# Graph products inside the edge counting, attention weights loaded ahead, and table lookups split over two products

### Which function is being tuned?

```python
# layer 0, graph convolution: degrees from the edges, then 3 rounds
out_deg = clip(segment_sum(ones, src), 1.0); in_deg = clip(segment_sum(ones, dst), 1.0)
for i in range(3):
    x = batchnorm(x) * gamma[i] + beta[i]
    h = x * out_deg ** -0.5
    agg = segment_sum(h[src], dst) * in_deg ** -0.5
    x = relu(agg @ W[i] + b[i])
# layer 1, graph attention: W1 is 512x1024, W2 is 1024x1024, Wfc is 1024x512
h = relu(gat_conv(x, src, dst, W1, a_src1, a_dst1, b1))   # projects x @ W, scores, attends over edges
h = relu(gat_conv(h, src, dst, W2, a_src2, a_dst2, b2))
y = h @ Wfc + bfc
# both layers, experts: the 4 (layer 0) or 2 (layer 1) best of 16 experts for each token
y = sum_e weight[t, e] * mlp_e(x[t])
```

### Which lines change?

It has three parts. (1) The first 7 of the 10 tiles' products of x and W in round 0 of the graph stage are issued in pieces after each window of the edge counting, in the four other banks; ScalarE copies them out unscaled, and VectorE scales them at the start of the graph stage. The sum of the counts by target is taken in three chunks, and its products with ones stand after the second and third aggregation rather than among the products with W. The last two windows of the out-degree are summed by VectorE in one operation. (2) W1, the first half of W2 and Wfc are loaded one stage earlier into memory of their own; the second half of W2 is still loaded as its stage begins, and the first tile does the products of the first half ahead of the wait for it. (3) In the routed loop the ring place is looked up in the middle of the up product and the expert after the first step of the down product.

```diff
...
 
-    FIFTH = NW // 5
-    zeros = ar.take(250, EC).bitcast(BF16)
+
+
+    SUMMED = [5, 10, 15, 20, 23]
+
+    spare = Arena(ar.whole, st.low_at, st.low_at + NCH)
+    zeros = spare.take(250, EC).bitcast(BF16)
     marks = ar.take(2 * GROUP * WIN * NT // 2, EC).bitcast(BF16).rearrange("p (u n) -> p u n", u=2 * GROUP)
-    parts = ar.take(NT * 5, TS).rearrange("p (t c) -> p t c", t=NT)
+    parts = spare.take(NT * 6, TS).rearrange("p (t c) -> p t c", t=NT)
     blank = ar.take(ROW)
     BANKS = 4
...
         def _(pe):
+            steps = [(t, k) for t in range(EARLY_TILES) for k in range(KT)]
+
+            def early_products(w):
+
+                for t, k in steps[w * len(steps) // NW:(w + 1) * len(steps) // NW]:
+                    if t == 0 and k == 0:
+                        pe.wait_ge(st.graph_w_loaded, 16)
+                        pe.wait_ge(x_ready, KT)
+                    if k == 0 and t >= 4:
+                        pe.wait_ge(st.early_placed, t - 3)
+                    last = pe.matmul(st.bank[BANKS + t % 4][0:TS, :], st.turned[:, k, t * TS:(t + 1) * TS],
+                                     st.graph_w[:, k, :], start=(k == 0), stop=(k == KT - 1))
+                    if k == KT - 1:
+                        last.then_inc(made, 1)
+
             pe.wait_ge(zeros_ready, 1)
...
         @block.scalar
         def _(act):
 
             for k in range(KT):
                 act.activation(st.turned[:, k, :], st.turned[:, k, :], ACT.Identity, scale=st.graph_scale[:, k:k + 1],
-                               bias=st.graph_shift[:, k:k + 1])
+                               bias=st.graph_shift[:, k:k + 1]).then_inc(x_ready, 1)
+            placed = 0
             for w in range(NW):
                 act.wait_ge(window_summed, w + 1)
                 act.copy(st.counts[:, :, w * WIN:(w + 1) * WIN],
                          st.bank[w % BANKS][0:TS, 0:WIN * NT].rearrange("p (n s) -> p s n", s=NT)).then_inc(counts_placed, 1)
-                if (w + 1) % FIFTH == 0:
-
+
+                while placed < EARLY_TILES and w * KT * EARLY_TILES // NW >= KT * (placed + 1):
+                    act.wait_ge(made, placed + 1)
+                    act.copy(st.early_h[placed], st.bank[BANKS + placed % 4][0:TS, :]).then_inc(st.early_placed, 1)
+                    placed += 1
+                if w + 1 in SUMMED:
+
+                    i = SUMMED.index(w + 1)
                     act.wait_ge(counts_placed, w + 1)
-                    c0, c1 = (w + 1 - FIFTH) * WIN, (w + 1) * WIN
+                    c0, c1 = SUMMED[i - 1] * WIN if i else 0, (w + 1) * WIN
                     for s in range(NT):
                         part = st.counts[:, s, c0:c1]
-                        act.activation(part, part, ACT.Copy, accum_out=parts[:, s, w // FIFTH:w // FIFTH + 1]
-                                       ).then_inc(part_summed, 1)
+                        act.activation(part, part, ACT.Copy, accum_out=parts[:, s, i:i + 1]).then_inc(part_summed, 1)
+            while placed < EARLY_TILES:
+                act.wait_ge(made, placed + 1)
+                act.copy(st.early_h[placed], st.bank[BANKS + placed % 4][0:TS, :]).then_inc(st.early_placed, 1)
+                placed += 1
 
...
 
     LAYERS = GNN_LAYERS
-    h = ar.take(NT * D, TS).rearrange("p (t d) -> p t d", t=NT)
+    h = st.early_h + [ar.take(D, TS) for _ in range(EARLY_TILES, NT)]
     agg = ar.take(4 * 512).rearrange("p (b n) -> p b n", b=4)
     w, w_loaded = st.graph_w, st.graph_w_loaded
     dst_row = ar.take(NODES)
...
     fc = [(f, c) for f in range(KT) for c in range(3)]
 
     fc_last = [(f, c) for c in range(3) for f in range(KT)]
+    SPREAD_AFTER = {1: (0, 1), 2: (2,)}
     TURN_AFTER = {5: (range(0, 4), 4), 9: (range(4, 8), 8), 11: (range(8, NT), 12)}
     ADD_AFTER = {6: range(0, 2), 7: range(2, 4), 10: range(4, 6), 11: range(6, NT)}
     with ExitStack() as ctx:
...
             dve.tensor_scalar(st.out_deg, st.out_deg, 1.0, None, ALU.max).then_inc(deg_ready, 1)
             dve.wait_ge(root_ready, 1)
             dve.reciprocal(src_norm, src_norm).then_inc(norm_ready, 1)
+            dve.wait_ge(norm_ready, 1)
+            for s in range(EARLY_TILES):
+                dve.tensor_scalar(h[s], h[s], src_norm[:, s:s + 1], None, ALU.mult).then_inc(early_scaled, 1)
+
             def stats_of(k, j):
                 c0, cn = CHUNKS[j]
                 dve.bn_stats(stats[:, k, 6 * j:6 * j + 6], X[:, k, c0:c0 + cn]).then_inc(stats_ready, 1)
...
                         last.then_inc(x_ready, 1)
                 if i == 0:
 
-                    dve.tensor_reduce(by_target, st.counts.rearrange("p s n -> p n s"), AX_X,
-                                      ALU.add).then_inc(targets_summed, 1)
+                    for c, (c0, cn) in enumerate(CHUNKS):
+                        dve.tensor_reduce(by_target[:, c0:c0 + cn], st.counts[:, :, c0:c0 + cn].rearrange("p s n -> p n s"),
+                                          AX_X, ALU.add).then_inc(targets_summed, 1)
                     for c, (c0, cn) in enumerate(CHUNKS):
                         dve.wait_ge(row_spread, c + 1)
-                        dve.tensor_scalar(dst_row[:, c0:c0 + cn], st.bank[4 + c][:, 0:cn], 1.0, None,
+                        dve.tensor_scalar(dst_row[:, c0:c0 + cn], st.bank[c][:, 0:cn], 1.0, None,
                                           ALU.max).then_inc(row_ready, 1)
                     for c, (c0, cn) in enumerate(CHUNKS):
                         dve.wait_ge(row_root, c + 1)
...
+                    if s >= 4 and i:
                         pe.wait_ge(h_ready, i * NT + s - 3)
                     for k in range(KT):
                         last = pe.matmul(st.bank[s % 4][0:TS, :], X[:, k, s * TS:(s + 1) * TS], w[:, k, :],
                                          start=(k == 0), stop=(k == KT - 1))
                     last.then_inc(h_made, 1)
-                    if i == 0 and s == NT - 3:
-                        pe.wait_ge(targets_summed, 1)
-                        for c, (c0, cn) in enumerate(CHUNKS):
-                            pe.matmul(st.bank[4 + c][:, 0:cn], st.ones[0:TS, :], by_target[:, c0:c0 + cn],
-                                      start=True, stop=True).then_inc(row_spread, 1)
-                if i == 0:
-                    pe.wait_ge(row_ready, 3)
                 pe.wait_ge(h_made, (i + 1) * NT)
                 pe.nop().then_inc(w_used, 1)
                 pe.wait_ge(h_ready, (i + 1) * NT)
+                if i == 0:
+                    pe.wait_ge(early_scaled, EARLY_TILES)
                 for n, (f, c) in enumerate(fc_last if i + 1 == LAYERS else fc):
                     c0, cn = CHUNKS[c]
                     if n >= 4:
                         pe.wait_ge(agg_scaled, i * 12 + n - 3)
                     for s in range(NT):
-                        last = pe.matmul(st.bank[4 + n % 4][:, 0:cn], h[:, s, f * P:(f + 1) * P],
+                        last = pe.matmul(st.bank[4 + n % 4][:, 0:cn], h[s][:, f * P:(f + 1) * P],
                                          st.counts[:, s, c0:c0 + cn], start=(s == 0), stop=(s == NT - 1))
                     last.then_inc(agg_ready, 1)
+                    if i == 0 and n in SPREAD_AFTER:
+
+                        for d in SPREAD_AFTER[n]:
+                            d0, dn = CHUNKS[d]
+                            pe.wait_ge(targets_summed, d + 1)
+                            pe.matmul(st.bank[d][:, 0:dn], st.ones[0:TS, :], by_target[:, d0:d0 + dn],
+                                      start=True, stop=True).then_inc(row_spread, 1)
...
                 if i:
                     act.wait_ge(moments_ready, i * KT)
                     act.activation(std, moments[:, :, 1], ACT.Sqrt, bias=st.eps).then_inc(std_ready, 1)
-                for s in range(NT):
+                for s in range(0 if i else EARLY_TILES, NT):
                     act.wait_ge(h_made, i * NT + s + 1)
-                    act.activation(h[:, s, :], st.bank[s % 4][0:TS, :], ACT.Copy,
+                    act.activation(h[s], st.bank[s % 4][0:TS, :], ACT.Copy,
                                    scale=src_norm[:, s:s + 1]).then_inc(h_ready, 1)
                 if i == 0:
...
+
+
+
+    ew = State()
+    ew.at = ar.at
+    flat = ar.take(KT * HEADS * HC)
+    ew.wide = flat.rearrange("p (k n) -> p k n", k=KT)
+    ew.linear = flat.rearrange("p (k n) -> p k n", k=2 * KT)
+    ew.loaded = [nc.alloc_semaphore(name=f"early_loaded{i}") for i in range(3)]
+
+    def load(i, to, rows):
+        return lambda sp: sp.dma_start(to, rows.rearrange("(k p) n -> p k n", p=P)).then_inc(ew.loaded[i], 16)
+
+    ew.load = [load(0, ew.wide, ins["L1_gnn_W1"]), load(1, ew.wide, ins["L1_gnn_W2"][0:KT * P, :]),
+               load(2, ew.linear, ins["L1_gnn_Wfc"])]
+    return ew
 
...
+                    w = ew.wide[:, k] if k < KT else late[:, k - KT]
+                    last = pe.matmul(st.bank[n % 4][0:TS, :], x, w[:, half * 512:(half + 1) * 512],
```

(118 more changed lines are left out.)

6 lines of the change are left out of this document (3 added, 3 removed).

### Where does the old version spend its time?

How to read it: one execution, slowest core, us unless ns; L and a number is a source line. 1 busy time by engine, 2 the same in 40 slices (tenths; PEclk the granted TensorE clock), 3 DMA queues, 4 the chain that set the end, 5 groups by cost and what they waited for, 6 DMA issues and landing times. The chain is left out here.

```text
span 2417.9 us, 26622 instructions
## 1 busy us (share of the span) xinstructions
PE 2183.7 (90%) x7344; PEld 1247.0 (52%) x7345; DVE 1001.3 (41%) x2721; ACT 511.2 (21%) x903; POOL 287.1 (12%) x317
## 2 busy tenths in 40 slices
PE   6998879999998988884998989979989989989997
PEld 3444434545455444443543468854468854535554
DVE  7957875302115522122033465512165412734543
ACT  1112221011103022222210144301154202301111
POOL 1200000000000044453210000000000010003333
PEclk9999999999999999997999999989999989999999
DMA  4003000000003257677001000020000010347774
GB/s 122 1 0 115 1 1 18 1 18 0 0 1 125 65 124 172 149 173 178 5 1 43 18 1 1 1 95 1 0 1 1 1 39 26 106 152 222 236 238 107
DMA packets 77185, 154.57 MB, mean 64 GB/s; under 512 B 10201, under 2 KB 21508, under 8 KB 77100
## 3 DMA queue, kind: packets, MB, share of 16 engines
q1 hardware_dynamic: 59436, 113.06, 14.1%
q0 software_dynamic: 17664, 40.43, 8.5%
HBM read 119.50 MB, written 36.18 MB: 64 GB/s over the span
## 5 line engine op out<-in xcount | busy, mean ns | idle before, releaser
L1849 PE MATMUL bank<-arena 125*125 125x257 f32 x1600 | 354.5, 382 | 4.7 <-DVE arena L1768 4.7
L1849 PEld LDWEIGHTS bank<-arena 125*125 125x125 f32 x1600 | 301.3, 188 | 60.1 <-DVE arena L1768 6.3
L2099 PE MATMUL bank<-arena 128*128 x832 | 257.5, 444 | 16.0 <-issue 8.8
L950 PE MATMUL bank<-arena 125*128 125x500 f32 (+1 forms) x720 | 253.0, 512 | 2.3 <-ACT arena L970 2.3
L1664 PE MATMUL bank<-arena 128*125 128x512 f32 x480 | 209.9, 597 | 8.9 <-DMA arena<-in_L_gnn_W 8.9
L478 PE MATMUL bank<-arena 128*125 128x512 f32 x480 | 213.7, 594 | 2.1 <-PEq L318 1.1
L2099 PEld LDWEIGHTS bank<-arena 128*128 128x128 f32 x832 | 152.0, 192 | 111.2 <-issue 61.3
L2119 PE MATMUL bank<-arena 128*128 x360 | 181.2, 611 | 25.0 <-issue 16.6
L950 PEld LDWEIGHTS bank<-arena 125*128 125x128 f32 x720 | 135.6, 189 | 120.1 <-issue 110.1
L2217 DVE TENSOR_TENSOR arena<-bank,arena 128x384 f32<-128x384 f32 (+1 forms) x104 | 51.7, 497 | 279.7 <-PE bank L2099 270.1
L1827 ACT ACTIVATE arena<-arena 125x625 f32<-125x625 f32 x160 | 134.5, 902 | 102.4 <-DVE arena L1768 102.2
(11 more groups left out here) (326 smaller groups left out, 2237.5 us busy)
## 6 DMA issues: line engine op xcount, KB each, us to landing
arena<-in_L_ffn_expert_w SPq DMA_DIRECT2D x16, 1536.0 KB
arena<-in_L_ffn_re_w SPq DMA_DIRECT2D x32, 512.0 KB, 8.2
arena<-in_L_ffn_expert_w SPq DMA_DIRECT2D x16, 768.0 KB
arena<-in_L_mix_Wqkv SPq DMA_DIRECT2D x6, 1024.0 KB, 16.3
arena<-in_L_ffn_expert_b SPq DMA_DIRECT2D x16, 384.0 KB
token_rows<-arena SPq DMA_DIRECT2D x2, 2500.0 KB
arena<-in_L_gnn_W SPq DMA_DIRECT2D x1, 4096.0 KB, 13.0
arena<-in_L_gnn_W SPq DMA_DIRECT2D x3, 1024.0 KB, 5.5
```

The costliest lines, as they stand in the source:

```text
L950: last = pe.matmul(st.bank[4 + n % 4][:, 0:cn], h[:, s, f * P:(f + 1) * P], st.counts[:, s, c0:c0 + cn], start=(s == 0), stop=(s == NT - 1))
L1849: return pe.matmul(st.bank[n % OUTS][0:TS, 0:ONCOL], prob[:, u % 2, s, j * TS:(j + 1) * TS], st.slots[:, head + 1, s, :], start=(s == 0), ...
L2099: last = pe.matmul(st.bank[UP[b][h]][:, 0:WP], xt[b][:, k, :], rt.ring[:, bass.ds(r, 1), k * W + h * WP:k * W + (h + 1) * WP].rearrange("p ...
```

### How long did it take before?

| | |
|---|---|
| time, median of 3 runs | 2422.84 us (2420.9 to 2426.71) |
| profiled execution: its own time / span | 2420.39 us / 2417.9 us |
| TensorE (PE) busy | 2183.7 us, 90% |
| VectorE (DVE) busy | 1001.3 us, 41% |
| ScalarE (ACT) busy | 511.2 us, 21% |
| granted TensorE clock, mean | 0.97 |

### Did it help?

The edit saved 2.2% of the run time.

The changed kernel takes 2370.76 us, median of 4 runs (2368.61 to 2371.32), against 2424.78 us for the kernel before in its runs beside it: a ratio of 0.9775, 95% interval 0.9757 to 0.9794, or 54.0 us less. The profiled execution took 2370.24 us, its span is 2368.2 us; before, the span was 2417.9 us.

What follows compares the result with a forecast made beforehand. The prediction took TensorE, busy 90% of the span, to set the end; gains of 28 us (attention weights), 17 us (graph products) and 11 us (lookups) sum to 56 us off 2423 us, giving 2367 us, range 2350 to 2388 us.

Steps and rivals of the forecast that it cites:

- The step from which all three were worked out: Whole kernel: TensorE, busy 90% of the span, sets the end, so each part is worth the TensorE idle time it removes.
- Attention weights: Attention stages: TensorE's waits for W1, W2 and Wfc, 30.7 us together, go, less 3 us for new small waits; gain 28 us.
- Graph products: Counting and graph stages: half of 25.7 us of moved products gained, with shorter out-degree tail and some waits; gain 17 us.
- Lookups: Routed loop: the double lookup's 16.6 us of stalls are hidden, but a faster loop meets the gathers; gain 11 us.
- The way to a slower kernel: Both lookup places stall, 43 us more; graph products gain nothing, attention loads give back half: 2451 us; chance of slower 0.03.

### Why was the prediction right?

**The main cause.** 33.1 of the 54.0 us come from loading the attention weights one stage ahead: with that part alone the kernel took 2390.19 us against 2423.29 us. The graph products amid the edge counting alone gave 13.8 us (2409.45 us), the split lookups alone 8.3 us (2415.0 us). The three sum to 55.2 us, against 54.0 us for the whole change, so in sum the parts hardly touch each other.

**The forecast.** 2367 us were predicted, with 2350 to 2388 us as the range; 2370.76 us were measured. That the total came within 4 us owes something to luck, as the sizes of all three terms were off, in both directions: 28, 17 and 11 us were forecast where 33.1, 13.8 and 8.3 us were measured. The step from which all three were worked out, that TensorE sets the end and each part is worth the idle time that it takes from TensorE, held for the attention loads only. In the counting stage TensorE's recorded waits for marks hardly fell, from 18.9 to 18.2 us, and the stage grew; in layer 0's routed loop the stalls that went were in large part replaced by waits for gathers.

**Attention weights: too small by 5 us.** TensorE had waited 8.9, 11.9 and 9.9 us for the three loads, and 3 us were set aside for new small waits. Of these 1.0 us came, ahead of W1's products; at the starts of the W2 and Wfc stages a wait of 1.0 us stood before as well. The first tile's products with W2's first half cover the load of the second half: loads of 2048 KB landed in a median of 8.4 us (all of W2, 4096 KB, took 13.0 us), and no wait of TensorE ends on it. What the term lacked is the granted clock after a wait. TensorE in the first 3.5 us of layer 1's first projection, before and after (busy us and records of PE first, granted clock third from the end):

```profile
1327.00:1330.50 3.50, 3.30 (x5) 1.49 (x6) 0.00 (x0) 0.00 (x0) 0.00 (x0) 0.57 0.32 131
```
```profile
1300.00:1303.50 3.50, 3.44 (x8) 1.60 (x9) 0.00 (x0) 0.00 (x0) 0.19 (x1) 1.00 0.23 88
```

After the wait of 8.9 us the products ran at a mean of 0.57 of 2.4 GHz: at 0.50, the lower level of 1.2 GHz, from 1327.2 to 1329.2 us, and at 1.00 from 1330.2 us on. Without the wait they run at 1.00 from the start, and the 160 records of this projection take 68.90 us where they took 70.31 us. By the Trainium skill, "TensorE: Matmul & The Clock Gate", section "What's actually happening", the chip sets this clock by how busy TensorE has recently been, and the two levels are all there is; the trace agrees, 0.50 and then 1.00. A long wait is thus paid twice. The first 16 records of products after the wait for Wfc took 8.41 us before and take 7.13 us after, 1.3 us more saved.

**Graph products: too large by 3 us.** The forecast took half of the 25.7 us of moved products as gained. Measured between the same points of both traces:

| stretch | before, us | after, us | change |
|---|---|---|---|
| first window to the end of the counting products | 142.8 | 156.9 | +14.1 |
| from there to the first graph product (tail of the out-degree) | 5.24 | 1.08 | -4.2 |
| products with W, to the first aggregation | 38.96 | 11.32 | -27.6 |
| aggregations of round 0, to the products of round 1 | 88.90 | 91.99 | +3.1 |

So 14.1 of the 25.7 us are paid again in the counting stage, and 11.6 us are gained, near the half that was taken. The reason is that VectorE and TensorE hold each other up through two buffers of marks: in the first 20 windows, whose bounds are known ahead, VectorE pauses only for a free buffer, and while TensorE does a piece of product none comes free. VectorE's idle time ahead of the marks rose from 23.5 to 36.5 us. A window grew from 5.05 to 5.66 us there, 20 times 0.61 us or 12.2 us, and the last piece, 1.88 us, stands behind the last window. In the last 5 windows, whose bounds VectorE reads as each begins, a window took 5.89 us before and 5.87 us after: VectorE stands idle 0.82 and 0.74 us ahead of the two groups of marks of a window before (327.25 and 330.16 us) and 0.85 and 0.74 us after (338.86 and 341.77 us), so the piece delays it no further there. That deeper buffers of marks would make the pieces free was not tried. The two smaller changes nearly cancel: the shorter tail, 4.2 us, and 3.1 us in the aggregations, of which 2.1 us are the products with ones that moved there. The four aggregations just cover the sum by target, 23.56 us of VectorE: TensorE waits 0.7 us for what follows from it.

**Lookups: too large by 3 us.** The forecast gave back 5.6 of the 16.6 us of stalls to the gathers. The trace of the changed kernel gives 12.9: stalls by "issue" in layer 0's routed loop fell from 25.4 us (16.6 at the double lookup, 8.8 at up products) to 9.9 us, and the waits for gathered rows rose from 10.1 to 23.0 us. The loop took 267.5 us and takes 264.8 us in the two profiles, less of a gain than the 8.3 us of the medians with the split lookups alone; as the same loop took 267.5 to 274.6 us in three profiles of kernels that do not change it, the medians are the measure. Its pace is set in good part by GpSimd: where a new expert begins, its add into the token sums waits for the add before it to land, and the next gather stands behind that add in GpSimd's order. GpSimd in the changed kernel, in order of time, around one change of expert:

```profile
888.27 1.60 POOL L2115 DMA_INDIRECT token_sums<-arena  x1 [0.30 <-issue]
...
891.07 1.01 POOL L2107 DMA_INDIRECT arena<-token_rows,arena  x1 [1.01 <-DVE arena L2301]
897.02 1.60 POOL L2115 DMA_INDIRECT token_sums<-arena  x1 [4.93 <-DMA token_sums<-arena]
898.64 0.18 POOL L2100 COPY arena<-arena 128x2 int32 x1
899.62 1.01 POOL L2107 DMA_INDIRECT arena<-token_rows,arena  x1 [0.80 <-POOL arena L2100]
```

The add at 897.02 waits 4.93 us, and the gather behind it comes 899.62 - 891.07 = 8.55 us after the one before, where TensorE is busy 4.7 us a tile (225.90 us for 48 tiles). By the Trainium skill, "DMA: Bandwidth & Descriptors", section "Rules for kernel authors", an accumulating DMA has to wait for the semaphore of an earlier one to the same bytes; the trace shows this kernel paying for that wait, 65.5 us of GpSimd's time in this loop. It had paid it before as well, 70.7 us (GpSimd's waits in the loop, before and after):

```profile
POOL token_sums L2032 <- DMA token_sums<-arena: 70.7, 19, 6.0
```
```profile
POOL token_sums L2115 <- DMA token_sums<-arena: 65.5, 20, 6.0
```

So the loop was in part at GpSimd's pace before the change, and a faster TensorE met that pace sooner than the 5.6 us given back allowed for. With odd tiles added into a tensor of their own, so that only the add two tiles back is waited for (and the odd tiles' sums are missing from the result), the loop took 250.3 us in place of 264.8 us. In that kernel the split lookups were worth 8.0 us by the medians (2345.86 against 2353.87 us), but the loops of the two profiles, 250.3 us with the split and 249.4 us without, do not show it. What they would be worth with GpSimd off the path altogether stays open.

The longer waits also cost clock: in the routed loop the granted clock is 0.99 before, and after the change, in two stretches,

```profile
980.80:985.40 4.60, 4.55 (x9) 2.46 (x10) 0.75 (x2) 0.00 (x0) 1.79 (x2) 0.50 0.16 17
988.20:992.40 4.20, 4.14 (x17) 2.28 (x16) 1.09 (x3) 1.48 (x3) 2.25 (x4) 1.00 0.73 97
```

behind a wait of 3.24 us for a gather TensorE runs at 0.50, the lower level, and 3 us later at 1.00 again; over the whole loop the clock is 0.95. Some sixty stalls of 0.4 us (25.4 us in 43 and 17 places) became fewer and longer waits; beside the short ones the clock had stayed at 0.99.

**The way to a slower kernel** that was named, a stall at each of the two places where a table is now looked up, did not occur: the ring lookup amid the up product leaves 3.3 us of stalls in 8 places, and none is left in layer 1's routed loop, where the trace of before had none either.

### What carries over to other kernels?

A wait of the engine that sets the end is worth its own length and, where the granted clock falls behind it, the slow restart: count both, and a load that can be issued a stage ahead into free memory was the surest gain here. Work moved into the gaps of one engine was free here only where the other engine of the pair pauses for a reason of its own; where the two hold each other up through two buffers, the filler delayed the pair by 0.61 of its 0.86 us. Before removing many short stalls, look at what comes next on the path: here, in the changed kernel's trace, waits behind a chain of gathers and adds took back 12.9 of 15.5 us, and as fewer, longer waits that lowered the clock.

### What did the runs show of the hardware?

- TensorE's clock fell behind some waits of 2 to 3 us for a gather, but not behind all: it was 0.50 after a wait of 3.24 us (980.85), while after 2.25 us (895.04) the four records of the next down product took 1.88 us, as at full clock.
- The sum of the counts by target, 12,500 values a partition read with a stride, took VectorE 23.47 us in one instruction, and 23.56 us in three.
- An add of 128 rows of 512 values into memory, issued from 888.27 to 889.87 us, let the next one start at 897.02 us: 7.2 us from the end of its issue.
